# An SSD stage with the next chunk's B, C and dt projected first and its state products made of high and low parts

## What was changed

At the start of step g TensorE now makes the projection of chunk g+1 to B, C and dt. The two products with the state are made of high and low parts: ScalarE writes the high parts of the state, of the decayed X, of B and of C, and GpSimd subtracts them for the low ones. B times the decayed X goes into the first two banks of `pd`, the transposes of y into the other two, and the out projection into `pa`, the bank of X's left half. VectorE makes dt's input right after the residual sum, the dt polynomial ahead of the gate, and the norm's statistics ahead of the skip term. The residual rows are loaded into `rr` itself, and the decayed X and its parts take room freed by other tiles.

```diff
         xf = k.sb("xf", [P, NH, HD])
-        xdec = k.sb("xdec", [P, NH, HD])
+        xdec, xdec_lo = (nc.alloc_sbuf_tensor_at(f"ssd_{n}", [P, NH, HD], dt, offset=start - 4 * (4 * NH + 4 * DI))
+                         for n, dt in (("xdec", F32), ("xdec_lo", F32R)))
+        xdec_hi = nc.alloc_sbuf_tensor_at("ssd_xdec_hi", [P, NH, HD], F32R, offset=start - 4 * (4 * NH + DI))
         state = k.sb("state", [P, NH, HD])
-        g_hi, g_lo = k.sb("g_hi", [P, IT, P], F32R), k.sb("g_lo", [P, IT, P], F32R)
+        st_hi, st_lo = k.sb("st_hi", [P, NH, HD], F32R), k.sb("st_lo", [P, NH, HD], F32R)
+        b_hi, b_lo = k.sb("b_hi", [P, NS], F32R), k.sb("b_lo", [P, NS], F32R)
+        ct_hi, ct_lo = k.sb("ct_hi", [P, NS], F32R), k.sb("ct_lo", [P, NS], F32R)
+        g_hi, g_f = k.sb("g_hi", [P, IT, P], F32R), k.sb("g_f", [P, IT, P])
+        g_lo = nc.alloc_sbuf_tensor_at("ssd_g_lo", [P, IT, P], F32R, offset=nc.sbuf_base - 4 * DI)
...
             def step(g, slot, turn, first, left):
-                if not first:
-                    sp.wait_ge(s_rr, g)
-                sp.dma_start(res[:], t["x_rows"][bass.ds(g * P, P), :]).then_inc(s_lr, 16)
                 if left == 2:
                     sp.wait_ge(s_p0, g + 1)
                     sp.wait_ge(s_p1, g + 1)
                 if not first:
                     sp.wait_ge(s_x1, g)
                     sp.dma_start(t["x1"][bass.ds(g * P - P, P), :], rr[:]).then_inc(s_out, 16)
+                    sp.wait_ge(s_out, 16 * g)
+                sp.dma_start(rr[:], t["x_rows"][bass.ds(g * P, P), :]).then_inc(s_lr, 16)
                 if left:
                     sp.wait_ge(s_g, g + 1)
                     z_load(g + 1)
...
                 nc.gpsimd.tensor_tensor(xdec[:], xs[:], ed[:, 1].unsqueeze(2).broadcast_to([P, NH, HD]),
                                         ALU.mult).then_inc(s_xdec, 1)
 
+            def parts(c):
+                pool.wait_ge(s_bhi, c + 1)
+                nc.gpsimd.tensor_tensor(b_lo[:], bcd[:, NH:NH + NS], raw(b_hi[:]), ALU.subtract).then_inc(s_blo, 1)
+                pool.wait_ge(s_cthi, c + 1)
+                nc.gpsimd.tensor_tensor(ct_lo[:], bct[:, NS:2 * NS], raw(ct_hi[:]), ALU.subtract).then_inc(s_ctlo, 1)
+
             def step(g, slot, turn, first, left):
                 if left:
-                    pool.wait_ge(s_yoff, g + 1)
+                    pool.wait_ge(s_xdhi, g + 1)
+                    nc.gpsimd.tensor_tensor(xdec_lo[:], xdec[:], raw(xdec_hi[:]), ALU.subtract).then_inc(s_xdlo, 1)
                     pool.wait_ge(s_ek, g + 1)
                     if not first:
                         pool.wait_ge(s_sa, 2 * g)
+                    pool.wait_ge(s_stlo, g + 1)
                     nc.gpsimd.tensor_tensor(state[:], state[:], ek[:].unsqueeze(2).broadcast_to([P, NH, HD]),
                                             ALU.mult).then_inc(s_sd, 1)
                 if not first:
                     inverse_deviation(nc, pool, mv[:], rstd[:], const[:], s_mv, s_eps, s_rstd, g)
                 if left:
+                    pool.wait_ge(s_sthi, g + 2)
+                    nc.gpsimd.tensor_tensor(st_lo[:], state[:], raw(st_hi[:]), ALU.subtract).then_inc(s_stlo, 1)
+                    parts(g + 1)
                     pool.wait_ge(s_ghi, g + 1)
                     nc.gpsimd.tensor_tensor(g_lo[:], g_f[:], raw(g_hi[:]), ALU.subtract).then_inc(s_glo, 1)
                     skip_and_decay(g + 1)
 
+            parts(0)
             skip_and_decay(0, True)
...
+            def b_high(c, first=False):
+                act.wait_ge(s_bc, c + 1)
+                if not first:
+                    act.wait_ge(s_st, c)
+                nc.scalar.activation(b_hi[:], bcd[:, NH:NH + NS], ACT.Copy).then_inc(s_bhi, 1)
+
+            def c_high(c):
+                act.wait_ge(s_bct, c + 1)
+                nc.scalar.activation(ct_hi[:], bct[:, NS:2 * NS], ACT.Copy).then_inc(s_cthi, 1)
+
+            def decayed_high(c):
+                act.wait_ge(s_xdec, c + 1)
+                nc.scalar.activation(xdec_hi[:], xdec[:], ACT.Copy).then_inc(s_xdhi, 1)
+
+            def state_high(c):
+                act.wait_ge(s_sa, 2 * c + 2)
+                nc.scalar.activation(st_hi[:], state[:], ACT.Copy).then_inc(s_sthi, 1)
 
...
             def step(g, slot, turn, first, left):
                 if left:
                     bc_copy(g + 1)
+                    decayed_high(g)
                     dt_exp(g + 1)
                     turned_copy(g + 1)
+                    c_high(g + 1)
+                    state_high(g)
+                    b_high(g + 1)
                 act.wait_ge(s_g, g + 1)
                 if not first:
                     act.wait_ge(s_op, g)
...
                 pe.wait_ge(s_dr, c + 1)
                 if not first:
                     pe.wait_ge(s_g, c)
+                    pe.wait_ge(s_sa, 2 * c)
                 for i in range(4):
                     rows = slice(32 * i, 32 * i + 16)
                     ins = pe.matmul(pd[:, i], d_lhs[rows, :], d_rhs[rows].rearrange("p r l -> p (r l)"),
 
             def step(g, slot, turn, first, left):
 
-                if first:
-                    pe.wait_ge(s_const, 7)
-                else:
-                    pe.wait_ge(s_sa, 2 * g)
+                if left:
+                    pe.wait_ge(s_lx[slot], 32 * turn + (32 if slot else 0))
+                    bc_proj(slot)
+                pe.wait_ge(s_stlo, g + 1)
                 pe.wait_ge(s_rel, g + 1)
+                pe.wait_ge(s_ctlo, g + 1)
                 for i in range(2):
-                    ins = pe.matmul(pd[:, i], bct[:, NS:2 * NS],
-                                    state[:, i * half:(i + 1) * half].rearrange("p h d -> p (h d)"),
-                                    start=True, stop=True)
+                    ins = product(pe, pd[:, i], (ct_hi[:], ct_lo[:]), (half_of(st_hi, i), half_of(st_lo, i)))
                 ins.then_inc(s_yoff, 1)
+                if left:
+                    turn_bc(g + 1)
 
                 pe.wait_ge(s_xs, g + 1)
                 pe.wait_ge(s_mix, g + 1)
                 ins.then_inc(s_ydiag, 1)
 
                 if left:
-                    pe.wait_ge(s_xdec, g + 1)
+                    pe.wait_ge(s_blo, g + 1)
+                    pe.wait_ge(s_xdlo, g + 1)
+                    pe.wait_ge(s_y1, g + 1)
+                    for i in range(2):
+                        ins = product(pe, pd[:, i], (b_hi[:], b_lo[:]), (half_of(xdec_hi, i), half_of(xdec_lo, i)))
+                    ins.then_inc(s_st, 1)
                     pe.wait_ge(s_xc, 2 * g + 2)
-                    for i, bank in enumerate((pa, pb)):
-                        ins = pe.matmul(bank[:], bcd[:, NH:NH + NS],
-                                        xdec[:, i * half:(i + 1) * half].rearrange("p h d -> p (h d)"),
-                                        start=True, stop=True)
-                    ins.then_inc(s_st, 1)
-
-                    pe.wait_ge(s_lx[slot], 32 * turn + (32 if slot else 0))
                     if not first:
                         pe.wait_ge(s_rr, g)
-                    bc_proj(slot)
+                    for kt in range(3):
+                        x_part(g + 1, slot, 0, kt)
+                    cb_product(g + 1)
+                    x_part(g + 1, slot, 0, 3)
 
                 pe.wait_ge(s_y, g + 1)
                 for j in range(IT):
-                    ins = pe.transpose(pd[:, j // 4, bass.ts(j % 4, P)],
+                    ins = pe.transpose(pd[:, 2 + j // 4, bass.ts(j % 4, P)],
                                        y[:, 2 * j:2 * j + 2].rearrange("p h d -> p (h d)"), ident[:])
                 ins.then_inc(s_yT, 1)
 
                 if left:
-                    turn_bc(g + 1)
-                    pe.wait_ge(s_sa, 2 * g + 1)
-                    for kt in range(2):
+                    for kt in range(4, IT):
                         x_part(g + 1, slot, 0, kt)
-                    cb_product(g + 1)
-                    for kt in range(2, IT):
-                        x_part(g + 1, slot, 0, kt)
-                    pe.wait_ge(s_sa, 2 * g + 2)
                     for kt in range(3):
                         x_part(g + 1, slot, 1, kt)
                     a_sums(g + 1)
 
                 pe.wait_ge(s_glo, g + 1)
                 if left:
-                    pe.wait_ge(s_na, g + 2)
-                else:
+                    pe.wait_ge(s_xc, 2 * g + 3)
+                elif not first:
                     pe.wait_ge(s_rr, g)
                 if first:
                     pe.wait_ge(s_owlo, WO)
                 for kt in range(IT):
-                    ins = product(pe, pc[:], (g_hi[:, kt], g_lo[:, kt]), (wo_hi[:, kt], wo_lo[:, kt]),
+                    ins = product(pe, pa[:], (g_hi[:, kt], g_lo[:, kt]), (wo_hi[:, kt], wo_lo[:, kt]),
                                   kt == 0, kt == IT - 1)
                 ins.then_inc(s_op, 1)
 
```

(67 more changed lines are left out.)

## The program it belongs to

```python
proj = x_branch @ x_proj_w.T
X = proj[..., :D_INNER].reshape(b, l, NHEADS, HEADDIM)          # 16 heads of 64
dt = proj[..., D_INNER:D_INNER + NHEADS]
Bm = proj[..., D_INNER + NHEADS:D_INNER + NHEADS + D_STATE]      # 128 wide
Cm = proj[..., D_INNER + NHEADS + D_STATE:]
dt = softplus(dt @ dt_proj_w.T + dt_proj_b)
A_scaled = -exp(A_log)[None, None, :] * dt
Y, _ = ssd(X * dt[..., None], A_scaled, Bm, Cm, CHUNK)
Y = Y + X * D[None, None, :, None]
Y = Y.reshape(b, l, D_INNER) * silu(z_branch)
return Y @ out_proj_w.T

# within ssd, by chunks:
Y_diag = einsum('bclgn,bcsgn,bghcls,bcsghp->bclghp', C, B, exp(segsum(A)), X)
states = einsum('bclgn,bghcl,bclghp->bcghpn', B, decay_states, X)  # and a scan over chunks
Y_off = einsum('bclgn,bcghpn,bghcl->bclghp', C, states, state_decay_out)
```

## Where the time went without the edit

| | |
|---|---|
| median of 3 runs | 2400.17 us (2397.37 to 2402.06) |
| profiled execution, its own time | 2397.72 us |
| its span | 2396.0 us |
| busy in the span: TensorE, VectorE, ScalarE, GpSimd | 96%, 66%, 35%, 31% |
| 440 to 480 us, in the middle of the SSD stage: TensorE busy | 40.00 of 40.00 us |
| same stretch: VectorE, ScalarE, GpSimd busy | 28.52, 10.51, 14.29 us |
| same stretch: granted TensorE clock, DMA share | 1.00, 0.25 |

### One profiled run, no edit

One profiled execution on the slowest core, in us unless ns is written; L12 is line 12 of the kernel. 1 busy time (PEld: TensorE's weight loads), 2 busy tenths in 40 slices (PEclk: granted clock), 3 DMA queues, 4 the chain that ended last, 5 costly groups with the idle time before them and its releaser, 6 DMA issues.

```text
span 2396.0 us, 30727 instructions
## 1 busy us (share of the span) xinstructions
PE 2291.3 (96%) x10684; PEld 1862.0 (78%) x10684; DVE 1581.2 (66%) x2362; ACT 849.5 (35%) x1376; POOL 734.1 (31%) x538
## 2 busy tenths in 40 slices
PE   8997999999988999999999899999999999999997
PEld 6786788888866888887887688777778778888885
DVE  5556677777755956576354766667677886666665
ACT  5444222222224322232222344333344444444441
POOL 0002333333331222243121433233233543333331
PEclk9998999999998999999999999999999999999999
DMA  5645222222205001000000211222101121111110
GB/s 202 221 149 162 62 71 70 70 70 70 70 31 194 18 18 36 5 18 18 1 1 1 79 53 53 79 79 80 53 27 53 53 88 53 53 53 53 53 35 36
DMA packets 91013, 155.37 MB, mean 65 GB/s; under 512 B 6289, under 2 KB 55441, under 8 KB 84257
## 3 DMA queue, kind: packets, MB, share of 16 engines
q1 hardware_dynamic: 90912, 154.07, 19.1%
HBM read 114.20 MB, written 39.85 MB: 64 GB/s over the span
## 4 chain that ended last, share of the span: by engine, by line
PE 59%; DVE 6%; issue 2%; ACT 1%; POOL 1%; DMA 1%; SPq 0%; POOLq 0%; DVEq 0%; ACTq 0%
PE attn_pvk L972 4%; PE attn_pvk L974 4%; PE attn_pvk L973 4%; PE attn_pq L972 2%; PE attn_pq L973 2%; PE attn_pq L974 2%; PE attn_po L972 2%; PE attn_po L973 2%; PE attn_po L974 2%; PE attn_pv L972 2%; PE attn_pv L973 2%; PE attn_pv L974 2%; PE attn_pv L86 2%; PE attn_pv L88 2%; PE attn_pv L87 2%
## 5 line engine op out<-in xcount | busy, mean ns | idle before, releaser
L2357 DVE TENSOR_TENSOR moe_a_lo<-moe_up_raw,moe_a_hi 128x512 fp32r<-128x512 f32 x192 | 182.8, 968 | 154.9 <-ACT moe_a_hi L1820 154.8
L1702 POOL TENSOR_TENSOR moe_h_lo<-moe_c_t,moe_h_hi 128x512 fp32r<-128x512 f32 x96 | 128.5, 1339 | 354.9 <-ACT moe_h_hi L1820 354.9
L972 PE MATMUL attn_pvk<-moe_b_hi,moe_a_hi 128*128 128x512 f32 x512 | 200.5, 392 | 14.0 <-ACT moe_c_last L1946 6.0
L974 PE MATMUL attn_pvk<-moe_b_hi,moe_a_lo 128*128 128x512 f32 x512 | 199.4, 389 | 0.0
L973 PE MATMUL attn_pvk<-moe_b_lo,moe_a_hi 128*128 128x512 f32 x512 | 199.3, 389 | 0.0
L1820 ACT ACTIVATE moe_c_t<-attn_pvk 128x512 f32<-128x512 f32 x192 | 113.2, 596 | 185.5 <-PE attn_pvk L974 183.8
L1097 POOL TENSOR_TENSOR ffn_h_lo<-ffn_h_f,ffn_h_hi 128x512 fp32r<-128x512 f32 x64 | 89.9, 1404 | 266.0 <-ACT ffn_h_hi L1150 266.0
L1293 DVE SCALAR_TENSOR_TENSOR acc<-attn_pvk,ffn_wts,acc 128x512 f32<-128x512 f32 x128 | 91.2, 749 | 89.0 <-PE attn_pvk L88 88.7
L1872 ACT ACTIVATE moe_c_t<-moe_c_t 128x512 f32<-128x512 f32 x96 | 60.4, 629 | 241.7 <-DVE moe_c_t L2429 241.7
L1820 ACT ACTIVATE moe_a_hi<-moe_up_raw 128x512 fp32r<-128x512 f32 x192 | 116.0, 624 | 56.4 <-POOL moe_up_raw L1672 56.4
L972 PEld LDWEIGHTS attn_pvk<-moe_b_hi,moe_a_hi 128*128 128x128 f32 x512 | 96.1, 188 | 37.9 <-issue 11.3
(11 more groups left out here) (491 smaller groups left out, 6509.5 us busy)
## 6 DMA issues: line engine op xcount, KB each, us to landing
moe_up_raw<-in_e_up SPq DMA_DIRECT2D x28, 1024.0 KB, 5.6
moe_dn_raw<-in_e_dn SPq DMA_DIRECT2D x28, 512.0 KB, 3.5
xh<-in_out_hi SPq DMA_DIRECT2D x32, 256.0 KB, 2.6
zs<-in_out_z SPq DMA_DIRECT2D x32, 256.0 KB, 3.2
xl<-in_out_lo SPq DMA_DIRECT2D x32, 256.0 KB, 3.4
ssd_z_raw<-zs SPq DMA_DIRECT2D x16, 512.0 KB, 3.8
in_w_raw<-in_in_w SPq DMA_DIRECT2D x4, 1024.0 KB, 7.3
x<-xh SPq DMA_DIRECT2D x8, 512.0 KB, 4.2
```

The source lines that it names most:

```text
L972: pe.matmul(out, lh, rh, start=first, stop=False, skip_group_check=True)
L974: return pe.matmul(out, ll, rh, start=False, stop=True, skip_group_check=True)
L1702: tt(h_lo[:, m, tok], src, raw(h_hi[:, m, tok]), ALU.subtract).then_inc(s_hlo, 1)
L2357: tt_(a_lo[q][:], src, raw(a_hi[q][:]), ALU.subtract).then_inc(s_alo, 1)
```

## Forecast, written ahead of the run

It took the VectorE and GpSimd loop, 29.0 to 30.2 us against about 28.8 for TensorE, to limit the chunk. A third of the saving, some 0.27 us per chunk, remains: 2400 minus 4 is 2396 us, range 2387 to 2409.

## Measured

Run time went up by 0.94%.

The time went from 2401.11 us (median of 4 runs) to 2422.99 us (2420.79 to 2426.14): a ratio of 1.0094, 95% interval 1.0079 to 1.0108. The change made the kernel slower by 0.9%, about 22 us. The profiled execution took 2425.01 us, its span is 2423.2 us, 27.2 us above the one before; so this pair of profiles lies somewhat further apart than the medians.

The account below looks back on a forecast made before the run.

Parts of the forecast that it names:

- TensorE saves about 0.7 us per chunk: Two products with the state per chunk, from parts instead of fp32: some 0.7 us saved, 10 to 11 us over 15 chunks.
- Projecting first: Projection to B, C and dt moved ahead: 3 us more cover for clamp, exponential and mix, paying nothing, no wait being visible.
- The loop through VectorE and GpSimd: From one set of exponents to the next: 29.0 to 30.2 us, against about 28.8 for TensorE.
- a third of the saving: Part of TensorE's saving expected to remain after the loop: some 0.27 us per chunk, giving 2396 us.
- the unlucky case: State's decay ahead of y plus skip, low parts falling on dt polynomial and exponent rows: loop 30.2 us, time 2410 us.
- How the two engines interleave: Order of VectorE's and GpSimd's work where both use SBUF; said to set the loop between 29.0 and 30.2 us.

## Review

### Why the prediction was wrong

The main cause of the 22 us: two subtractions of GpSimd, the low part of the state and the low part of the gated y, shut VectorE out of SBUF on the path to the next chunk's exponents. The first holds a step of the dt polynomial (2.30 us, 0.17 alone), the second the first exponent row, the first of the short steps that write the operands of the exponents' matmuls (1.87 us, 0.29 alone). TensorE, which had had no gap there, then waits 1.92 us per chunk, 26.9 us in all. With only the first subtraction moved to a time when VectorE is idle, all work kept, the kernel took 2392.73 us, 7 us below the one before, and that wait was 0.8 us in all. The Trainium skill's page "SBUF — State Buffer", section "SBUF: two separate sides", calls the port pair that VectorE and GpSimd share an exclusive lock, held by whichever starts first for its whole instruction; the ends that lie 0.03 and 0.08 us behind GpSimd's agree.

- *TensorE saves about 0.7 us per chunk, 28.8 us of work instead of 29.55.* Held. The product of C with the state's parts takes 1.39 us for 1.72, and 30.7 us of chunk (low part of the decayed X at 442.64, the next at 473.38) less 1.92 of wait leaves 28.8. The 29.55 was one chunk; in the mean it was 29.47 before, and 28.86 with the one subtraction moved.
- *Projecting first is worth nothing by itself, as the mix is already in time.* Held where one chunk follows another: with fp32 products in the new order the kernel took 2397.35 us, against 2400.11 of the kernel before beside it, a ratio whose interval (0.9981 to 1.0001) just holds 1, and its chunks took 29.49 us in the mean, where those before took 29.47. In the first chunk alone TensorE did wait for the clamp (ScalarE's first step on the exponents) and the mix, 5.4 us before the change and 2.6 us after.
- *The loop through VectorE and GpSimd takes 29.0 to 30.2 us, so a third of the saving remains.* This step failed: the mechanism was the right one, its size was not. The loop takes 30.7 us, beyond the top of the bounds. The low part of g was put on the last exponent row; it falls on the first, a single-input multiplication by a mask, and holds that row and all behind it by 1.6 us (0.29 us became 1.87; with that subtraction cut to an eighth the kernel took 2395.73 us). The low part of the state on the dt polynomial was counted only in the unlucky case; it falls there in 14 of 15 chunks, 2.1 us each time. The unlucky case itself had both meetings and came to 30.2 us and 2410 us, so the meetings were under-sized there too.
- *How the two engines interleave was left open, and an expected 2396 us was taken from within that range.* It needs a loop of 29.28 us; the middle of the range, 29.6, would have left nothing of the saving, and the prediction names no row for the lower value. The interleaving of the meeting that cost most is fixed: ScalarE's high part of the state follows the state's sum at once (449.37 to 449.40 us) and the subtraction follows that, so the polynomial's step took 2.31 us in the mean of ten chunks, as in the one shown. A range over chances was put on something that the order of the instructions decides. One clash did go the lucky way, y plus skip ahead of the state's decay, and it did not help enough.
- *The clock was left out.* In the wake of three of the 14 gaps the granted clock fell to 0.83 or 0.84 over 10 us, about 5 us in all. With the one subtraction moved, and the gaps with it, it stood at 1.00 from 280 to 680 us. That the gaps bring the clock down is likely from this and not shown by itself.

The spans of the two profiles lie 27.2 us apart, and by the clamps, of which each chunk has one, this splits as follows. From the second chunk's clamp to the last one's the time grew from 412.5 to 436.0 us, 23.4 more: TensorE's work -9 (0.66 times 14), waits +27, clock +5. With the one subtraction moved this stretch took 404.0 us. The step from the first clamp to the second became 3.2 us shorter, 2.7 us were added ahead of the first clamp (241.9 before, 244.6 us after) and 4.3 us behind the last one. What exactly makes these 2.7 and 4.3 us was not tried.

### What to carry to other kernels

In this kernel, trading TensorE time for elementwise parts pays only where the parts find a free moment: place each GpSimd subtraction against VectorE's timeline, because a 16-column step that meets it costs the rest of the 2.4 us subtraction. Where a loop runs over several engines and its length comes near TensorE's own, walk it through in the order of the queues and price as certain every meeting that this order fixes. Meetings also hang together: with the first one gone, the second shrank from 1.87 to 0.64 us without being touched. Moving one instruction of an engine that has time was worth 30 us here, where the matmuls saved are worth some 10; most of the 30 undoes what the change itself had cost, and 7 us remain against the kernel before.

### What the runs showed of the hardware

VectorE instructions with a single SBUF tensor input were shut out as well as those with two: a multiplication by a constant (128x16) took 2.30 us beside GpSimd's subtraction and 0.17 us without, one by a mask column (128x128) 1.87 and 0.29 us, and y plus the skip term, which has two, 2.81 us beside the state's decay before the change and 1.33 us ahead of it after. y times its decay, which reads PSUM and took 1.22 to 1.23 us, was not held back beside GpSimd's 2.35 us subtraction of the decayed X's parts, nor held that back. The same section of the Trainium skill's "SBUF — State Buffer" names VectorE's instructions in a two-port performance mode beside those with two SBUF inputs as the ones that take the lock; the constant's and the mask's steps, with one tensor from SBUF to SBUF, agree if they run in such a mode, which no run here shows by itself.
